# Expert stages of a six-stage transformer kernel: up projection scaled by the router's share in PSUM, three up banks, and the next tile's router spread over the units

## The diff under test

The expert stages get a block of their own. The up product goes round three PSUM banks (order 0, 1, 2 five times, then 1); VectorE multiplies the bank in place by the share, which ScalarE has copied to SBUF, and only then by the Silu. Silu results and h have four buffers, the parts of h eight, and down follows four units behind. The router gets a PSUM bank of its own and keeps some of its values (e, score, weight, the rests) there; its steps for the next tile stand at ten units from 2 to 12, and the norm's steps for the tile after that at units 9 to 15. The rows of the norm are written by ScalarE (scale and bias, the bias made by GpSimd) in place of VectorE, and the low part of the normed tile is cut by GpSimd in place of VectorE. The zero part opens the sum in y. The feed-forward stages keep their order of work.

```diff
+    def offset(self, pool, t):
+
+        self.nc.gpsimd.tensor_tensor(self.minus_mean[:, :], self.mv[:, :, 0], self.k.minus_one[:, :],
+                                     ALU.mult).then_inc(self.negated, 1)
+        pool.wait_ge(self.negated, t + 1)
+        pool.wait_ge(self.rstd_done, t + 1)
+        self.nc.gpsimd.tensor_tensor(self.shift_by[:, :], self.minus_mean[:, :], self.rstd[:, :],
+                                     ALU.mult).then_inc(self.offset_done, 1)
+
+    def norm_rows_act(self, act, t, parity):
+        act.wait_ge(self.offset_done, t + 1)
+        act.wait_ge(self.rstd_done, t + 1)
+        wait(act, self.n_turned, t - 1)
+        for c in range(CH):
+            part = self.nc.scalar.activation(
+                self.rows[parity][:, c * P:(c + 1) * P], self.bank[:, c * P:(c + 1) * P],
+                ACT.Identity, bias=self.shift_by[:, c:c + 1], scale=self.rstd[:, c:c + 1])
+        part.then_inc(self.normed, 1)
+
...
+    def cut_low_pool(self, pool, t, parity):
+        pool.wait_ge(self.n_copied, t + 1)
+        pool.wait_ge(self.n_high, t + 1)
+        self.nc.gpsimd.tensor_tensor(self.low[parity][:, :],
+                                     self.full[parity % len(self.full)][:, :],
+                                     self.high[parity][:, :], ALU.subtract).then_inc(self.n_low, 1)
...
-    def __init__(self, nc, k, m, norm):
-        self.nc, self.k, self.norm, self.bank = nc, k, norm, norm.bank
+    def __init__(self, nc, k, m, norm, bank):
+        self.nc, self.k, self.norm, self.bank = nc, k, norm, bank
+
+        def part(n, width):
+            return bank[:, n * CH * EXPERTS:n * CH * EXPERTS + CH * width].rearrange(
+                "p (c n) -> p c n", c=CH)
...
-        self.e = m.sb("e", [P, CH, EXPERTS], F32)
+        self.e = part(1, EXPERTS)
...
-        self.score = m.sb("score", [P, CH, EXPERTS], F32)
+        self.score = part(2, EXPERTS)
...
-        self.weight = m.sb("weight", [P, CH, EXPERTS], F32)
-        self.rest = m.sb("rest", [P, CH, ROUTED], F32)
-        self.rest2 = m.sb("rest2", [P, CH, ROUTED], F32)
+        self.weight = part(1, EXPERTS)
+        self.rest = part(0, ROUTED)
+        self.rest2 = part(2, ROUTED)
...
+    def add_up(self, dve, t):
+        vector, link = self.nc.vector, self.steps.link
+        dve.wait_ge(self.e_done, t + 1)
+        link(vector.tensor_reduce(self.total[:, :], self.e[:, :, :], AX.X, ALU.add))
+        link(vector.reciprocal(self.inverse[:, :], self.total[:, :]))
+
     def choose(self, dve, t):
         vector, link = self.nc.vector, self.steps.link
         real = self.biased[:, :, 0:EXPERTS]
-        dve.wait_ge(self.e_done, t + 1)
-        link(vector.tensor_reduce(self.total[:, :], self.e[:, :, :], AX.X, ALU.add))
-        link(vector.reciprocal(self.inverse[:, :], self.total[:, :]))
...
-        real = self.biased[:, :, 0:EXPERTS]
...
+
+    def weigh(self, dve, t):
+        vector, link = self.nc.vector, self.steps.link
+        real = self.biased[:, :, 0:EXPERTS]
...
-def gated_block(nc, k, prefix, units, w_gate, w_up, w_down, routed, source=None, sink=None):
+UP_SLOTS = (0, 1, 2) * 5 + (1,)
+
+
+def up_back(u):
+
+    return next(d for d in range(1, SLICES + 1) if UP_SLOTS[u - d] == UP_SLOTS[u])
+
+
+def moe_block(nc, k, prefix, source=None):
+
+
+
+    LAG = 4
+    HOLD = 8
+    KEEP = 4
+    units = SLICES
+    with ExitStack() as ctx:
+        m = Memory(nc, ctx, prefix)
+        gate = [m.ps(f"gate{i}") for i in range(2)]
+        up = [m.ps(f"up{i}") for i in range(3)]
+        y, bank, route = m.ps("y"), m.ps("bank"), m.ps("route")
+        norm = Norm(nc, k, m, bank)
+        router = Router(nc, k, m, norm, route)
+        share = [m.sb(f"share{i}", [P, TILE], F32) for i in range(2)]
+        gated = [m.sb(f"gated{i}", [P, TILE], F32) for i in range(KEEP)]
+        h = [m.sb(f"h{i}", [P, TILE], F32) for i in range(KEEP)]
+        h_high = [m.sb(f"h_high{i}", [P, TILE], F32R) for i in range(HOLD)]
+        h_low = [m.sb(f"h_low{i}", [P, TILE], F32R) for i in range(HOLD)]
+        (gate_done, up_done, silu_done, shared_done, h_done, high_done, low_done, y_added,
+         share_done, share_copied, down_done, zero_done, x_loaded) = m.sems(
+             "gate_done up_done silu_done shared_done h_done high_done low_done y_added "
+             "share_done share_copied down_done zero_done x_loaded")
+
+        far = dict(copy=9, turn=12, moments=12, aggregate=13, deviation=13, rows=15)
+        near = dict(back=0, high=1, low=1, logits=2, shift=2, exp=3, total=4, choose=5, search=6,
+                    mark=7, weigh=8, cut=9, cut_rest=10, diagonals=10, w_turn=11, w_copy=11,
+                    share=12, share_copy=12)
+        block = m.block()
+
+        def prepare_next(steps, prepare, t, parity, u):
+
+            for s in steps:
+                if far.get(s) == u and not (isinstance(t, int) and t >= TILES - 2):
+                    prepare(s, t + 2, parity)
+                elif near.get(s) == u and not is_last(t):
+                    prepare(s, t + 1, 1 - parity)
+
+        @block.sync
+        def _(sync):
+            def load(t, parity):
+                wait_first(sync, x_loaded, t * 16)
+                sync.dma_start(column(k.xT, t), column(source, t)).then_inc(x_loaded, 16)
+
+            if source is not None:
+                over_tiles(sync, load)
+
+        @block.scalar
+        def _(act):
+            def high(n, u):
+
+                act.wait_ge(h_done, n + 1)
+                wait(act, down_done, n - HOLD + 1)
+                nc.scalar.activation(h_high[u % HOLD][:, :], h[u % KEEP][:, :],
+                                     ACT.Copy).then_inc(high_done, 1)
+
+            def prepare(s, t, parity):
+                if s == "copy":
+                    if source is not None:
+                        act.wait_ge(x_loaded, (t + 1) * 16)
+                    norm.copy_in(act, t)
+                elif s == "rows":
+                    wait(act, zero_done, t - 1)
+                    norm.norm_rows_act(act, t, parity)
+                elif s == "high":
+                    wait(act, up_done, units * (t - 1))
+                    wait(act, router.logits_done, t)
+                    norm.cut_high(act, t, parity)
+                elif s == "exp":
+                    router.exponentials(act, t)
+                elif s == "w_copy":
+                    router.copy_turned(act, t, parity)
+                elif s == "share_copy":
+                    act.wait_ge(share_done, t + 1)
+                    wait(act, shared_done, units * (t - 1))
+                    nc.scalar.activation(share[parity][:, :], route[:, :],
+                                         ACT.Copy).then_inc(share_copied, 1)
+
+            steps = ("copy", "high", "exp", "w_copy", "share_copy", "rows")
+            for s, t in (("copy", 0), ("rows", 0), ("high", 0), ("copy", 1), ("exp", 0),
+                         ("rows", 1)):
+                prepare(s, t, t)
+
+            def tile(t, parity):
+                for u in range(units):
+                    n = t * units + u
+                    act.wait_ge(gate_done, n + 1)
+                    wait(act, h_done, n - KEEP + 1)
+                    nc.scalar.activation(gated[u % KEEP][:, :], gate[u % 2][:, :],
+                                         ACT.Silu).then_inc(silu_done, 1)
+                    if u == 1 and is_first(t):
+                        prepare("w_copy", 0, 0)
+                        prepare("share_copy", 0, 0)
+                    if u or not is_first(t):
+                        high(n - 1, (u - 1) % units)
+                    prepare_next(steps, prepare, t, parity, u)
+
+            over_tiles(act, tile)
+            high(TILES * units - 1, units - 1)
+
+        @block.gpsimd
+        def _(pool):
+            def prepare(s, t, parity):
+                if s == "deviation":
+                    wait(pool, norm.normed, t)
+                    norm.deviation(pool, t)
+                    norm.offset(pool, t)
+                elif s == "low":
+                    norm.cut_low_pool(pool, t, parity)
+                elif s == "diagonals":
+                    wait(pool, zero_done, t - 1)
+                    router.diagonals(pool, t, parity)
+
+            steps = ("low", "diagonals", "deviation")
+            for s, t in (("deviation", 0), ("low", 0), ("deviation", 1), ("diagonals", 0)):
+                prepare(s, t, t)
+
+            def tile(t, parity):
+                for u in range(units):
+                    n = t * units + u
+                    pool.wait_ge(high_done, n + 1)
+                    nc.gpsimd.tensor_tensor(h_low[u % HOLD][:, :], h[u % KEEP][:, :],
+                                            h_high[u % HOLD][:, :],
+                                            ALU.subtract).then_inc(low_done, 1)
+                    prepare_next(steps, prepare, t, parity, u)
+
+            over_tiles(pool, tile)
+
+        @block.vector
+        def _(dve):
```

(207 more changed lines are left out.)

59 lines of the change are left out of this document (15 added, 44 removed).

## What the kernel has to compute

```python
x = x + 0.5 * _L0_ffn_ref(_layernorm(x), ...)          # expert stage ("moea")
x = x + _L0_attn_ref(_layernorm(x), ...)               # attention over the batch ("heads")
x = x + 0.5 * _L0_ffn_ref(_layernorm(x), ...)          # expert stage ("moeb")
x = x + 0.5 * _L1_ffn_ref(_layernorm(x), ...)          # "ffna"
x = x + _L1_attn_ref(_layernorm(x), ...)               # "seq"
x = x + 0.5 * _L1_ffn_ref(_layernorm(x), ...)          # "ffnb"

def _L0_ffn_ref(...):                                  # I = 64, E_R, E_Z = 32, 8, K = 6
    scores = softmax(x @ classifier_weight.T)          # 40 experts
    _, topk_idx = top_k(scores + bias, K)
    topk_w = take_along_axis(scores, topk_idx) * 2.5
    w_full = zeros((T, 40)).at[rows, topk_idx].add(topk_w)
    out = x * w_full[:, 32:].sum(-1, keepdims=True)    # the zero experts
    for e in range(32):                                # the routed experts
        gate, up = split(x @ Wgu[e].T, 2)
        out = out + w_full[:, e, None] * (silu(gate) * up @ Wd[e].T)
    return out
```

## Where the time went without the edit

| What | before |
|---|---|
| median of 3 runs (lowest, highest) | 3234.35 us (3232.32, 3238.24) |
| profiled execution, its own time | 3239.15 us |
| span of the profile | 3237.4 us |
| PE busy | 2651.7 us (82%) |
| VectorE (DVE) busy | 2665.5 us (82%) |
| ScalarE (ACT) busy | 1809.7 us (56%) |
| GpSimd (POOL) busy | 2118.4 us (65%) |
| mean granted clock of TensorE | 0.968 |
| first and last gate product of the first expert stage | 42.6 and 705.4 us from the start |
| in each expert stage: product L698 / h L703 on DVE, x256 | 175.2 us (684 ns) / 175.9 us (687 ns) |
| in each expert stage: Silu L608 / high part L581 on ACT, x256 | 151.3 us (591 ns) / 160.6 us (627 ns) |
| low part L635 on POOL, x256 | 332.7 us (1300 ns), first stage |

### Its profile

The page is one execution under the profiler, slowest core; times in us unless marked ns, Lnnn a source line. Parts: engine busy times, 40 slices in busy tenths (PEclk is TensorE's granted clock), DMA queues, the critical chain, the costliest instruction groups (busy, mean ns, idle before and its releaser), DMA issues. The chain is left out here.

```text
span 3237.4 us, 77949 instructions
## 1 busy us (share of the span) xinstructions
PE 2651.7 (82%) x25776; PEld 2025.0 (63%) x25776; DVE 2665.5 (82%) x4396; ACT 1809.7 (56%) x3079; POOL 2118.4 (65%) x1318
## 2 busy tenths in 40 slices
PE   4989888977577777777777775698988898989989
PEld 3767666765455555555555554476766676768867
DVE  5777777768899999999999996577787786757766
ACT  4555555546466656566565654355555554656655
POOL 2555555546699999999999997455555554742246
PEclk9999999998799999999999998899999999989999
DMA  3000000015311111111111111000000000000001
GB/s 109 1 1 1 1 1 1 0 53 116 71 31 35 37 34 31 33 29 33 29 36 38 33 31 72 40 1 1 1 1 1 1 1 1 0 1 0 0 14 39
DMA packets 85625, 77.44 MB, mean 24 GB/s; under 512 B 62832, under 2 KB 71408, under 8 KB 83952
## 3 DMA queue, kind: packets, MB, share of 16 engines
q1 hardware_dynamic: 83360, 71.35, 8.1%
q10 hardware_dynamic: 2128, 4.62, 0.4%
HBM read 50.76 MB, written 25.17 MB: 23 GB/s over the span
## 5 line engine op out<-in xcount | busy, mean ns | idle before, releaser
L1205 POOL TENSOR_TENSOR heads_e<-heads_e,heads_inverse 128x2048 f32<-128x2048 f32 x256 | 1048.4, 4102 | 96.6 <-ACT heads_inverse L1170 91.5
L1178 ACT ACTIVATE heads_e<-heads_score 128x1024 f32<-128x1024 f32 x512 | 511.2, 1024 | 385.6 <-PE heads_score L1075 372.1
L1129 DVE TENSOR_REDUCE heads_top<-heads_score 128x64 fp32r<-128x1024 f32 x512 | 600.3, 1214 | 12.0 <-PE heads_score L1065 12.0
L1136 DVE TENSOR_REDUCE heads_total<-heads_e 128x128 f32<-128x2048 f32 x256 | 582.5, 2276 | 0.0
L635 POOL TENSOR_TENSOR moeb_h_low<-moeb_h,moeb_h_high 128x512 fp32r<-128x512 f32 x256 | 332.8, 1300 | 271.4 <-ACT moeb_h_high L581 271.1
L635 POOL TENSOR_TENSOR moea_h_low<-moea_h,moea_h_high 128x512 fp32r<-128x512 f32 x256 | 332.7, 1300 | 271.1 <-ACT moea_h_high L581 271.0
L1075 PE MATMUL heads_score<-heads_top,heads_minus 128*128 128x512 f32 x1024 | 364.3, 450 | 132.8 <-DVE heads_top L1129 126.7
L1088 PE MATMUL heads_heads<-heads_e,heads_values 128*32 128x128 f32 x8192 | 290.8, 281 | 115.5 <-ACT heads_heads_out L1160 112.4
L1075 PEld LDWEIGHTS heads_score<-heads_top,heads_minus 128*128 128x128 f32 x1024 | 160.6, 191 | 284.4 <-DVE heads_top L1129 265.1
L1065 PEld LDWEIGHTS heads_score<-heads_queries,heads_keys 128*128 128x128 bf16 x8192 | 266.4, 100 | 113.2 <-issue 74.6
L1065 PE MATMUL heads_score<-heads_queries,heads_keys 128*128 128x64 bf16 x8192 | 304.6, 196 | 32.9 <-DMA heads_queries<-thirds_q 18.7
(11 more groups left out here) (316 smaller groups left out, 6092.7 us busy)
## 6 DMA issues: line engine op xcount, KB each, us to landing
heads_keys<-thirds_k SPq DMA_DIRECT2D x512, 32.0 KB
heads_queries<-thirds_q SPq DMA_DIRECT2D x512, 32.0 KB
thirds_q<-heads_in_thirdsq SPq DMA_DIRECT2D x48, 128.0 KB, 2.3
thirds_k<-heads_in_thirdsk SPq DMA_DIRECT2D x48, 128.0 KB, 2.3
xT<-in_xT SPq DMA_DIRECT2D x16, 256.0 KB, 2.7
x_kept<-xT SPq DMA_DIRECT2D x1, 4096.0 KB, 11.1
heads_kept<-heads_heads_out SPq DMA_DIRECT2D x256, 16.0 KB
heads_out_heads<-heads_kept SPq DMA_DIRECT2D x4, 1024.0 KB, 14.0
```

The source lines that it names most:

```text
L1129: nc.vector.tensor_reduce(top[half][:, :], score[slot][:, :].rearrange("p (b q) -> p q b", b=BATCH), AX.X, ALU.max).then_inc(top_done, 1)
L1136: nc.vector.tensor_reduce(total[slot % 2][:, :], e[slot][:, :, :, :].rearrange("p a q t -> p q a t"), AX.XY, ALU.add).then_inc(summed, 1)
L1178: nc.scalar.activation(e[c][:, :, half * HALF:(half + 1) * HALF, :], score[slot][:, :].rearrange("p (a t q) -> p a q t", a=BATCH // 2, t=2 ...
L1205: nc.gpsimd.tensor_tensor(e[piece][:, :, :, :], e[piece][:, :, :, :], inverse[piece % 2][:, :].unsqueeze(1).unsqueeze(3).broadcast_to([P, ...
```

## A guess before measuring

PE was taken to bound the expert stages; a tile falling from 42.2 to about 37.5 us, counted as 4.5 us times 32 tiles, saves 145 us, giving 3090 us, range 3045 to 3145.

## Measured

Run time went down by 3.7%.

The kernel takes 3115.72 us (median of 4, 3112.25 to 3118.23) where the one before takes 3234.91 us; the ratio is 0.963, 95% interval 0.9614 to 0.9647. The spans of the two profiles differ by 3237.4 - 3116.4 = 121.0 us.

What follows compares the result with a forecast made beforehand.

Steps and rivals of the forecast that it cites:

- the third up bank and the spread router take nearly all of the waits away: Expert stages: PE's waits for h (33.2 us) and routing weights (8.5 us), 3.7 us a tile, would nearly all go.
- the operations at 1388 and 1302 ns fall towards 324: VectorE, expert stages: the additions shorten towards a same-size product's 324 ns, their operands now coming from PSUM.
- PE alone needs 36 to 37 us a tile: Expert stages: units 33.0 us a tile, plus an estimated 3 to 4 us for transposes, logits, zero part and share.
- a tile some 37.5 with small new waits: Expert stages: a tile falls from 42.2 to about 37.5 us, allowing 0.5 to 1 us of new waits at its end.
- 4.5 us a tile, times 32 tiles, 145 us: Both expert stages: total saving forecast from the saving per tile over 32 tiles, mostly on the path.
- the in-place product and longer queues could make new waits of over 5 us a tile: Expert stages, PSUM product and ScalarE and GpSimd queues: strongest way to end slower, about 3260 us; slower given 0.04.

## Looking back

### Why the prediction was nearly right in time, and in part wrong about what did it

**The main cause.** In the kernel before, three router operations on VectorE lasted 1.30 to 1.39 us where others of their size lasted 0.29 to 0.33, because both their operands lay in SBUF and a subtraction of 1.3 us on GpSimd was under way; each ended 0.15 to 0.2 us after it. They stood in three of four consecutive units, which VectorE entered late, after 2.7 us of idle for a Silu that the router's Exp and its table loads held up on ScalarE. VectorE fell behind, h came late, and PE waited for the up banks and the turned weights: 41.7 us in 480. Putting the router's values into PSUM in the kernel before, and nothing else, made these operations 0.30 to 0.33 us long, though they still started beside GpSimd's, and the kernel 88 us faster (3148.7 us, ratio 0.9725, 0.9709 to 0.9741), of the 119 us that the whole change gives. The remaining 31 us (39.2 to 37.7 us a middle tile, less what the first tiles lose) belong to the rest together; the runs do not split them among the parts. In the changed kernel the spread router steps do nearly all of it without the place, as the next step shows; spreading them alone in the kernel before was not tried.

**That the third up bank and the spread router take nearly all of the waits away.** This is the step that failed, by half: the bank did nothing, and the spreading works, though not by the way that was forecast. With two up banks the changed kernel took 3115.2 us, the same as with three (3115.7). The wait was recorded at the up bank, but its cause was the late VectorE. The spreading works because the steps then miss GpSimd's operations: with the values put back in SBUF and the steps left spread the kernel took 3118.6 us, the addition and the weighing at 326 and 324 ns. Lumps with the values in PSUM cost little too, 3120.8 us. Only with both undone did the weighing and a subtraction last 1.25 to 1.30 us again, PE wait 2.4 us a tile for the turned weights, and the kernel take 3212.6 us. In the changed kernel place and spread are two cures for one fault, and either is nearly enough; undoing one at a time shows almost nothing. So the forecast of the time came near partly by luck: it took the waits to go, and they went for a reason that it did not name.

**That the operations at 1388 and 1302 ns fall towards 324, since their operands come from PSUM.** Right in the numbers: 325 and 329 ns. The reason is not needed in the changed kernel, where they are as short with the operands in SBUF (326 and 324 ns); in the kernel before, PSUM alone made them short (325 and 328). And the prediction counted this as VectorE's load, one gain among others, where it alone gave 88 us.

**That PE alone needs 36 to 37 us a tile, and a tile some 37.5 with small new waits.** Right, nearly: 37.7 us, of which 0.3 us are waits (3.5 us in some 13 tiles), so PE alone needs 37.4. VectorE's 29 us a tile (367.2 us busy in 480), ScalarE's and GpSimd's 25 leave PE as the limit.

**4.5 us a tile, times 32 tiles, 145 us.** This term was mis-sized, and it makes the difference between 3090 forecast and 3115.7 measured. (From 42.2 to 37.5 would be 4.7 us; 4.4 were measured.) They were saved in 28 tiles, the middle ones: 61.9 us in the first stage and 63.1 in the second, 125 in all. The last tile of a stage has no next tile to prepare and had little wait to lose (32.9 us before, 32.6 after). The first tile became longer, 47.3 us for 40.0 in the first stage and 47.2 for 40.1 in the second, though the first starts 5.6 us earlier. Its gate products no longer wait for its router, but PE then waits in the first units. From the timeline of the changed kernel:

```profile
42.33 1.12 PE L365 MATMUL moea_bank<-ident,moea_rows 128*128 128x128 f32 x4 [2.38 <-ACT moea_rows L345]
...
47.11 0.61 PE L760 MATMUL moea_route<-moea_turned,sel 96*128 96x512 bf16 x1 [0.69 <-ACT moea_turned L539]
...
51.59 1.90 PE L437 MATMUL moea_route<-wc,moea_full 128*128 128x40 f32 x8 [1.31 <-ACT moea_high L375]
...
53.87 0.63 PE L257 MATMUL moea_gate<-moea_low,wg_high 128*128 128x512 f32 x1
54.29 0.63 PE L258 MATMUL moea_gate<-moea_high,wg_high 128*128 128x512 f32 x1
```

The rows of tile 1, the share of tile 0 and the high part of tile 1 hold it up in turn, 4.4 us in all, and its matmuls step in 0.42 to 0.43 us until 58 us; before, the step fell to 0.23 us at 48.6 us. The windows of the profile show a granted clock of 1.00 in both stretches, but the first clock record of either trace stands only where the steps get short, at 58.5 us and at 47.6 us. With two up banks in place of three the records begin at 45.1 us. There the same step of 0.43 us, from 51.7 to 55 us, goes with a granted clock of 0.50 (window, length, busy time of PE, PEld, DVE, ACT, POOL, granted clock, DMA):

```profile
52.00:55.00 3.00, 3.00 (x8) 2.32 (x8) 1.08 (x3) 1.77 (x3) 2.88 (x3) 0.50 0.30 87
```

So by its steps PE ran at the lower level in the first tile until 58 us, and its clock rose some 10 us later than in the kernel before. With two up banks, where part of these steps were 0.23 us, the first tile took 44.9 us.

**That the in-place product and longer queues could make new waits of over 5 us a tile.** They did not: the in-place product took 699 ns for 684, and ScalarE and GpSimd, each busy for 25 of the 37.7 us, had room for their added work.

### What to carry to other kernels

A wait names the buffer that came late, not what made it late: before adding a bank, go back along the engine that owes it and look for operations whose time is several times that of others of their size, and for what runs beside them. Where two cures for one fault go in together, undo both as well as each, and add one alone to the kernel before; here each single undoing would have called the cure useless. Count a saving per tile only over the tiles that have it: the first and last of a stage go their own way.

### What the runs showed of the hardware that was not expected

- A cast on VectorE with one SBUF operand also met GpSimd's operation: it took 0.98 us beside it (router lumped, with its values in SBUF) and 0.22 us where it stood free (the kernel before). The Trainium skill, SBUF — State Buffer, section "Who interferes with whom", counts casts among the operations that can take the shared pair of ports; this row agrees.
- With the router lumped and its values in SBUF, PE was idle for 2.3 to 2.4 us in each of 12 tiles. At 7 of these waits the granted clock fell to 0.50 (the 1.2 GHz level) for some 3 us, with matmuls stepping in 0.43 instead of 0.23 us, and then rose to 1.00 (2.4 GHz) again; at the other 5, equally long, it stayed at 1.00. In the kernel before, waits of up to 1.6 us left the granted clock at 1.00 over 100 to 580 us. The Trainium skill, TensorE: Matmul & The Clock Gate, part 1, describes these two levels.
- A longer lag between up and down, with more buffers, cost time: with three units in place of four, and fewer buffers, the kernel took 3106.2 us in place of 3115.7.
